# Row sums of attention: from additions on GpSimd to accumulating DMA, with a new order of steps

## What was changed

The tiles' sum over the key steps leaves GpSimd. `begin_sums` copies the four tiles of a unit's first step into `sums` with one plain DMA from SyncE's queue, and for each further step GpSimd issues two DMAs (`add_half`) that add two tiles each into `sums`. GpSimd folds the four tiles into one in the following unit's first step of its list (`fold`). The block-wise transpose and reduction of VectorE (`sum_groups`, written into the free half of `top`) stand in the fourth step, both halves of the output product in the second step, the q projection at the head of the fourth. The last unit's sums are turned by TensorE (`turn_last_sums`) and reduced from PSUM (`invert_last_sums`). Some buffers share room. The core of the diff:

```diff
     KPC = KT // CH
     U = NH * NB
     SUB, PV = 5, 6
-    STEPS = U * CH + 9
+    LAST_OUT = (U + 1) * CH + 3
...
 
+    def outputs(u, c):
+
+        if u == U + 1 and c < 2:
+            return (c,)
+        return (0, 1) if c == 1 and 3 <= u <= U else ()
...
             job(("q", *divmod(u + 1, NB)))
         if s < 3:
             job(("k", 0, s + 1))
         if u % NB == NB - 1 and u < U - 1:
             job(("k", u // NB + 1, c))
-        if c == 3 and 2 <= u < U + 2:
-            job(("out", u - 2, 0))
-        if c == 0 and 3 <= u < U + 3:
-            job(("out", u - 3, 1))
+        for half in outputs(u, c):
+            job(("out", u - 3, half))
+        if (u, c) == (U + 1, 2):
+            job(("sum", U - 1))
+        if s >= LAST_OUT:
+            job(("out", U - 1, s - LAST_OUT))
         g, pairs = values(s)
...
+            sums = sb("at_sums", [P, KPC, BT])
             acc = sb("at_acc", [P, BT])
+            bo = acc[:, 0:D]
+            group_sums = sb("at_group_sums", [P, KPC * TPB])
+            token_sums = sb("at_token_sums", [P, KPC * TPB])
             oT_hi, oT_lo = sb("at_oT_hi", [P, BT], F32R), sb("at_oT_lo", [P, BT], F32R)
             rsum = sb("at_rsum", [P, 2, TPB])
-            acc_turned = sb("at_acc_turned", [P, BT])
-            group_sums = sb("at_group_sums", [P, KPC * TPB])
-            token_sums = sb("at_token_sums", [P, KPC * TPB])
             psum_s = ps("at_psum_s", [P, KPC, BT])
             psum_o = ps("at_psum_o", [P, BT])
             psum_m = ps("at_psum_m", [P, BT])
...
+            def wait_sums(eng, u, c, half):
+                if c == 0:
+                    eng.wait_ge(sums_begun, 16 * (u + 1))
+                else:
+                    eng.wait_ge(sums_added[half], 16 * (u * (CH - 1) + c))
+
             def probabilities_read(eng, c):
                 eng.wait_ge(pv_done, (U - 2) * CH + c + 1)
...
+                    sp.dma_start(bo, w["at_bo"][0, :].partition_broadcast(P)).then_inc(loaded, 16)
                     load_v(sp, 0)
                     load_o(sp, 0)
+                    def begin_sums(u):
+                        sp.wait_ge(exp_done, 2 * u * CH + 2)
+                        if u >= 1:
+                            sp.wait_ge(folded, 2 * u)
+                        sp.dma_start(sums[:], prob[u % 2][:, 0:KPC, :]).then_inc(sums_begun, 16)
+
                     def move_sums(u):
                         sp.wait_ge(row_sums, 4 * u + 2)
-                        if u >= 1:
-                            sp.wait_ge(token_sums_loaded, 16 * u)
                         to = sum_rows.rearrange("(a i) (g t) -> i a g t", a=4, g=4)
                         for g in range(4):
                             sp.dma_start(to[:, :, g, :], group_sums[bass.ts(g, 32), :].rearrange("i (a t) -> i a t", a=4)
-                                         ).then_inc(group_sums_stored, 16)
-                        sp.wait_ge(group_sums_stored, 64 * (u + 1))
+                                         ).then_inc(sums_moved, 16)
+                        sp.wait_ge(sums_moved, 80 * u + 64)
                         if u >= 1:
                             sp.wait_ge(row_sums, 4 * u)
-                        sp.dma_start(token_sums[:], sum_rows).then_inc(token_sums_loaded, 16)
+                        sp.dma_start(token_sums[:], sum_rows).then_inc(sums_moved, 16)
 
                     for s in range(STEPS):
                         h, t = divmod(s, NB * CH)
                         if t == 3 and h + 1 < NH:
                             sp.wait_ge(w_ready, jobs["k", h, NB - 1] + 1)
                             load_qk(sp, 1, h + 1)
-                        if t == 9 and 1 <= h < NH:
...
                         last.then_inc(pv_done, 1)
 
+                    def turn_last_sums():
+                        key = ("sum", U - 1)
+                        claim(key)
+                        pe.wait_ge(folded, 2 * (U - 1) + 1)
+                        for t in range(TPB):
+                            last = nc.tensor.transpose(bank(key)[:, bass.ts(t, P)], acc[:, bass.ts(t, P)], ident[:])
...
+                        if c == 3 and u + 1 < U:
+                            project(0, *divmod(u + 1, NB))
                         if u < U:
                             score(u, c)
                         if c == 0 and 1 <= u <= U:
                             turn_top(u - 1)
-                        if c == 1 and u + 1 < U:
-                            project(0, *divmod(u + 1, NB))
                         if s < 3:
                             project(1, 0, s + 1)
                         if u % NB == NB - 1 and u < U - 1:
                             project(1, u // NB + 1, c)
-                        if c == 3 and u == U:
-                            project_out(u - 2, 0)
-                        if c == 0 and u == U + 1:
-                            project_out(u - 3, 1)
+                        if u == U + 1:
+                            for half in outputs(u, c):
+                                project_out(u - 3, half)
                         if 0 <= pu < U:
                             weigh(pu, pc)
                         if c == 0 and 1 <= u <= U:
                             spread_top(u - 1)
-                        if c == 3 and 2 <= u < U + 2 and u != U:
-                            project_out(u - 2, 0)
-                        if c == 0 and 3 <= u < U + 3 and u != U + 1:
-                            project_out(u - 3, 1)
+                        if u <= U:
+                            for half in outputs(u, c):
+                                project_out(u - 3, half)
+                        if (u, c) == (U + 1, 2):
+                            turn_last_sums()
+                        if s >= LAST_OUT:
+                            project_out(U - 1, s - LAST_OUT)
                         g, pairs = values(s)
                         for n in pairs:
                             project_v(g, n)
...
+                        if u >= 2:
+                            wait_sums(act, u - 2, c, half)
                         act.wait_ge(scored, n + 1)
...
                                 if half == 0:
                                     split_hi(eu, ec)
-                        if c == 1 and u + 1 < U:
-                            project_hi(0, *divmod(u + 1, NB))
+                            if c == 3 and half == 0 and u + 1 < U:
+                                project_hi(0, *divmod(u + 1, NB))
                         if s < 3:
...
@@ -1949,23 +1986,31 @@
                                                 ALU.max).then_inc(w_free, 1)
 
                     def sum_groups(u):
-
-                        dve.wait_ge(sum_ready, u + 1)
-                        nc.vector.transpose(acc_turned[:], acc[:]).then_inc(row_sums, 1)
+                        turned = top[:, (u + 1) % 2, :]
+                        dve.wait_ge(folded, 2 * (u + 1))
+                        nc.vector.transpose(turned, acc[:]).then_inc(row_sums, 1)
                         dve.wait_ge(row_sums, 4 * u + 1)
                         if u >= 1:
-                            dve.wait_ge(group_sums_stored, 64 * u)
+                            dve.wait_ge(sums_moved, 80 * (u - 1) + 64)
                         nc.vector.tensor_reduce(group_sums[:].rearrange("p (a t) -> p t a", a=4),
...
                         nc.vector.reciprocal(rsum[:, u % 2, :], rsum[:, u % 2, :]).then_inc(row_sums, 1)
 
+                    def invert_last_sums():
+                        key, u = ("sum", U - 1), U - 1
+                        dve.wait_ge(w_ready, jobs[key] + 1)
+                        nc.vector.tensor_reduce(rsum[:, u % 2, :], bank(key).rearrange("p (t k) -> p t k", t=TPB), AX.X,
+                                                ALU.add).then_inc(w_free, 1)
+                        dve.wait_ge(w_free, jobs[key] + 1)
+                        nc.vector.reciprocal(rsum[:, u % 2, :], rsum[:, u % 2, :]).then_inc(row_sums, 1)
...
+                        if c == 3 and 2 <= u < U + 1:
+                            sum_groups(u - 2)
                         if u < U:
                             largest(u, c, 0)
                         if c == 0 and 1 <= u <= U:
                             row_max(u - 1)
+                        if c == 3 and u + 1 < U:
+                            project_lo(0, *divmod(u + 1, NB))
                         if u < U:
                             largest(u, c, 1)
-                        if c == 1 and u + 1 < U:
-                            project_lo(0, *divmod(u + 1, NB))
                         if s < 3:
                             project_lo(1, 0, s + 1)
                         if u % NB == NB - 1 and u < U - 1:
                             project_lo(1, u // NB + 1, c)
-                        if c == 2 and 2 <= u < U + 2:
-                            sum_groups(u - 2)
-                        if c == 3 and 2 <= u < U + 2:
-                            invert_sums(u - 2)
```

(114 more changed lines are left out.)

14 lines of the change are left out of this document (5 added, 9 removed).

## The computation

```python
q = q.reshape(B, S, NUM_HEADS, HEAD_DIM)   # 1, 2048, 16, 128; k and v likewise
scores = jnp.einsum('bqhd,bkhd->bhqk', q, k) / jnp.sqrt(jnp.float32(HEAD_DIM))
attn = jax.nn.softmax(scores, axis=-1)
out = jnp.einsum('bhqk,bkhd->bqhd', attn, v).reshape(B, S, NUM_HEADS * HEAD_DIM)
return _mxfp4_matmul(out, wo_codes, wo_scales) + bo
```

## Baseline

| | |
|---|---|
| time, median of 3 | 2693.77 us (2691.39 to 2694.98) |
| the profiled execution | 2695.6 us, span 2693.8 us |
| PE busy | 2562.2 us, 95% of the span |
| DVE busy | 2153.8 us, 80% |
| ACT busy | 1669.6 us, 62% |
| POOL busy | 2180.4 us, 81% |
| mean granted TensorE clock | 0.988 of full speed |

### Profiler output for the unedited kernel

One profiled execution on the slowest core, in us unless ns is written; L12 is line 12 of the kernel. 1 busy time (PEld: TensorE's weight loads), 2 busy tenths in 40 slices (PEclk: granted clock), 3 DMA queues, 4 the chain that ended last, 5 costly groups with the idle time before them and its releaser, 6 DMA issues. The chain is left out here.

```text
span 2693.8 us, 32626 instructions
## 1 busy us (share of the span) xinstructions
PE 2562.2 (95%) x10837; PEld 1849.5 (69%) x10837; DVE 2153.8 (80%) x3080; ACT 1669.6 (62%) x1914; POOL 2180.4 (81%) x1109
## 2 busy tenths in 40 slices
PE   7986999799999999999999999999999999996998
PEld 2333776677777777777777777776777777764877
DVE  5767676588888888888888888888888888887365
ACT  2234232477767777776777677767767777775165
POOL 2543899299989998998899899889989998997466
PEclk9998999999999999999999999999999999998999
DMA  2002565100000000000000000000000000003721
GB/s 72 0 0 67 162 175 172 34 13 5 9 19 3 13 5 17 5 10 5 17 13 1 21 5 9 5 17 5 9 21 1 13 5 9 1 5 68 250 71 56
DMA packets 122488, 93.73 MB, mean 35 GB/s; under 512 B 55423, under 2 KB 110962, under 8 KB 122067
## 3 DMA queue, kind: packets, MB, share of 16 engines
q1 hardware_dynamic: 119346, 84.43, 11.1%
q0 software_dynamic: 2976, 7.22, 0.8%
HBM read 64.95 MB, written 27.56 MB: 34 GB/s over the span
## 5 line engine op out<-in xcount | busy, mean ns | idle before, releaser
L1940 DVE TENSOR_TENSOR at_top<-at_psum_s,at_top 128x512 f32<-128x512 f32 x960 | 662.0, 690 | 190.1 <-ACT at_prob L1847 166.9
L1847 ACT ACTIVATE at_prob<-at_psum_s 128x1024 f32<-128x1024 f32 x512 | 521.4, 1018 | 347.4 <-PE at_psum_s L883 347.4
L2079 POOL TENSOR_TENSOR at_p_lo<-at_prob,at_p_hi 128x1024 fp32r<-128x1024 f32 x256 | 616.3, 2408 | 4.7 <-PE at_psum_o L883 3.5
L1853 ACT ACTIVATE at_prob<-at_prob 128x1024 f32<-128x1024 f32 x512 | 538.5, 1052 | 109.0 <-DVE at_prob L1929 107.7
L1929 DVE TENSOR_TENSOR at_prob<-at_prob,at_psum_m 128x1024 f32<-128x1024 f32 x512 | 604.0, 1211 | 0.0
L2108 POOL TENSOR_TENSOR at_acc<-at_acc,at_prob 128x1024 f32<-128x1024 f32 x189 | 453.3, 2398 | 82.7 <-ACT at_prob L1853 71.1
L1772 PE MATMUL at_psum_o<-at_prob,at_v 128*128 128x512 f32 x1024 | 483.1, 594 | 7.6 <-issue 3.7
L2112 POOL TENSOR_TENSOR at_acc<-at_acc,at_prob 128x1024 f32<-128x1024 f32 x189 | 454.8, 2406 | 0.0
L881 PE MATMUL at_psum_s<-at_q_hi,sw_gate_up_hi 128*128 128x512 f32 x1024 | 402.6, 393 | 5.4 <-DVE sw_gate_up_lo L1921 5.4
L882 PE MATMUL at_psum_s<-at_q_lo,sw_gate_up_hi 128*128 128x512 f32 x1024 | 401.5, 392 | 0.0
L883 PE MATMUL at_psum_s<-at_q_hi,sw_gate_up_lo 128*128 128x512 f32 x1024 | 400.3, 391 | 0.0
(11 more groups left out here) (348 smaller groups left out, 4602.9 us busy)
## 6 DMA issues: line engine op xcount, KB each, us to landing
ef_gate_up<-in_ef_gate_up SPq DMA_DIRECT2D x8, 1024.0 KB, 13.3
at_wq_split<-lf_pieces SPq DMA_DIRECT2D x8, 512.0 KB, 2.9
at_wk_split<-lf_pieces SPq DMA_DIRECT2D x8, 512.0 KB, 3.4
at_wv_split<-lf_pieces SPq DMA_DIRECT2D x8, 512.0 KB, 3.0
at_wo_split<-lf_pieces SPq DMA_DIRECT2D x8, 512.0 KB, 3.7
at_sum_rows<-at_group_sums SPq DMA_DIRECT2D x256, 2.0 KB, 1.5
ef_down<-in_ef_down SPq DMA_DIRECT2D x8, 512.0 KB, 12.6
ef_rows_in<-ef_zeros SPq DMA_DIRECT2D x23, 128.5 KB, 6.8
```

The source lines that it names most:

```text
L1847: nc.scalar.activation(pair(u, c, half), psum_s[:, 2 * half:2 * half + 2, :], ACT.Copy).then_inc(kept, 1)
L1853: nc.scalar.activation(part, part, ACT.Exp, scale=SCALE).then_inc(exp_done, 1)
L1940: nc.vector.tensor_tensor(top[:, u % 2, :], psum_s[:, t, :], top[:, u % 2, :], ALU.max).then_inc(maxed, 1)
L2079: nc.gpsimd.tensor_tensor(p_lo[:, at, :], part, p_hi[:, at, :].bitcast(F32), ALU.subtract).then_inc(p_lo_ready, 1)
```

## Measured

Slower: a run takes 1.7% more time than it did.

The changed kernel takes 2740.23 us (median of 4 runs, 2737.83 to 2740.78) against 2694.38 us for the kernel before on the same chip: a ratio of 1.017 with a 95% interval of 1.0152 to 1.0188. It is slower, by about 46 us. The profiled execution has a span of 2736.0 us, 42 us more than before.

The account below looks back on a forecast made before the run. The prediction took TensorE to bound attention. It took 5 us for GpSimd's relief and more even steps plus 4 us at the end, 9 us in all, off 2693.8 us, giving 2685 us, between 2662 and 2716.

Parts of the forecast that it names:

- TensorE bounds attention, with about 18 us of idle time: In attention: TensorE is busy nearly throughout, its shown waits some 18 us over roughly 1900 us, and no matmuls go away.
- 5 us from the relief of GpSimd "and for the more even steps": In attention: less GpSimd work and more even steps recover 5 us, a part of TensorE's some 18 us of waits.
- GpSimd was to fall to about half: In attention: GpSimd, busy 367.17 us of 400, falls to about half as seven additions per block and head go.
- The DMAs fit into the step: In each attention block: the copy and six accumulations need 12 to 22 us of roughly 30, so the chain just fits.
- A pair was to land within 5 to 7 us: In each attention step: two half additions by DMA land within 5 to 7 us, inside a step of about 7.5 us.
- The strongest way to the other side: In attention: pairs take 8 us or more, GpSimd's split comes late, about 1 us per block, 2755 us; slower had chance 0.30.
- 4 us back at the end of attention: At the last block: row sums skip DRAM, transpose to reciprocal takes about 2 us instead of 6.4, giving 4 us back.

## Afterwards

### Why the prediction was wrong

**Main cause.** The kernel became slower by 46 us because of the new order of the steps, not because of the accumulating DMAs. With the order changed and the sums still added by GpSimd it took 2740.3 us, the time of the whole change (2740.2 us). Inside the order, the largest piece is the place of the two output halves at the end of TensorE's second step: their four scaled additions on VectorE (1.66 us) push the low part of the attention output back, and TensorE's value products of the third step must wait for it, in 40 of 64 units and for 32.6 us in all as shown. Letting VectorE make that low part ahead of one subtraction of 1.21 us brought the time from 2740.2 to 2709.4 us. In the kernel before, the same subtraction stood ahead of it and TensorE waited for the low part only twice, 2.9 us in all, so what is new ahead of it are the four additions. That they are the cause is read from the order of VectorE's work; moving the output halves back alone was not run. The next piece is the q projection in the fourth step, just ahead of the scores that need it: put back in the second, it brought 2709.4 to 2698.7 us. Together 42 of the 46 us. The remaining 4 us (ratio 1.0012, interval 1.0002 to 1.0021) stand, as far as the trace shows them, near the end of attention, where TensorE waits once for 5.8 us for GpSimd, which had waited 5.7 us for the last accumulating DMAs; that this one wait is all of it was not tested.

**TensorE bounds attention, with about 18 us of idle time.** Right, and it holds in both directions. It was the reason to expect little from relief; it should also have been the warning that any microsecond by which VectorE or ScalarE comes late at a hand-over can be paid in full. Before, TensorE idled some 4 us in 400, after it 9.5.

**5 us from the relief of GpSimd "and for the more even steps".** This is the step that failed. The prediction counted the moves of the output halves and the q projection as a gain, for the more even steps, and did not look at the deadlines on the other engines. They decide here: between the output halves and the value products TensorE had only 2.7 us of scores, and VectorE had 1.66 + 1.21 + 0.68 = 3.55 us to do, which could be added up from the diff and the durations of the profile before. The term was -5 us and came out at about +46 us. That the relief of GpSimd gives at most little was right: with the low part made first, 2178.5 us of busy GpSimd (sums by additions) and 1612.6 us (sums by DMA) gave the same 2709.4 us; with the q projection back in the second step the same comparison was not run. GpSimd was to fall to about half and fell to 60% (240.67 us of 400), because issuing the 378 accumulations kept it busy 330.4 us, which the prediction left out; as TensorE hardly waited for GpSimd, that cost nothing visible.

**The DMAs fit into the step.** Right in size: 3.1 us of all 16 engines were estimated for one accumulation of 512 KB at double cost, and the page after gives 39.7% of 16 engines over 2736 us for 378 of them and a little else, or 2.9 us each. (A plain copy of 1 MB took some 3.3 us, an estimate from the growth of the other queue's share, 11.1% of 2694 us before and 18.5% of 2736 us after, for 63 copies; so adding cost not quite twice a plain copy.) A pair was to land within 5 to 7 us. One accumulation took 5.3 us, and with the second issued 0.95 us later a pair takes about 6.2 us, an estimate from these two. By the Trainium skill ("DMA: Bandwidth & Descriptors", section "Anatomy of one DMA — SWDGE (gpsimd) path"), which gives about 2.0 us plus bytes over 436 GB/s for a DMA from GpSimd, a plain one of 512 KB would take about 3.2 us, an estimate by that page; the accumulations here, two in flight at a time, took 5.3 us, so the trace is above it.

**The strongest way to the other side** was that an accumulation pair takes 8 us and GpSimd's split comes late, at 2755 us. That the time came near it is luck, for this mechanism did not happen: TensorE waited 3.6 us in all for that split. What the accumulating DMAs do harm is something the prediction did not name, the small DMAs that carry the block sums. With the DMA sums in the old order, where VectorE reads them one step after they are sent, VectorE waited 171.6 us for them in 1700 us and the kernel took 2961.4 us, part of it at a lower granted clock (0.93 in one stretch against 1.00). In the new order VectorE reads them two steps after they are sent and did not wait for them between 600 and 2300 us. The later places of block sums and output halves need not cost anything themselves: with them kept, the low part made first and q back in the second step, the kernel with DMA sums took 2698.7 us. But nothing was won either, as the relief of GpSimd gave nothing that the runs show.

**4 us back at the end of attention.** The way itself got shorter as forecast, but the time did not come back. The last unit's sums took 6.33 us from VectorE's transpose to the end of the reciprocal before, through DRAM, and 2.03 us after, through TensorE, which is the "about 2 us" of the prediction. Start (us), duration and engine in the kernel before, then in the changed one:

```profile
2462.24 0.70 DVE L1954 STREAM_TRANSPOSE at_acc_turned<-at_acc 128x512 f32<-128x512 f32 x1
...
2468.39 0.18 DVE L1967 RECIPROCAL at_rsum<-at_rsum 128x4 f32<-128x4 f32 x1
2468.67 1.66 DVE L1983 SCALAR_TENSOR_TENSOR x_tok<-at_psum_w,at_rsum,x_tok 128x256 f32<-128x256 f32 x4
...
2506.33 1.09 PE L1812 MATMUL at_psum_w<-ident,at_acc 128*128 128x128 f32 x4 [10.94 <-DVE at_acc L2061]
...
2508.18 0.18 DVE L2012 RECIPROCAL at_rsum<-at_rsum 128x4 f32<-128x4 f32 x1
...
2509.45 1.40 DVE L85 BATCH_NORM_STATS2 bn_stats<-x_tok 128x6 f32<-128x256 f32 x4
...
2511.17 1.63 DVE L2028 SCALAR_TENSOR_TENSOR x_tok<-at_psum_w,at_rsum,x_tok 128x256 f32<-128x256 f32 x4
```

Before, VectorE did a low-part subtraction and the statistics of the next norm while the sums were on their way, and scaled the output 0.1 us after the reciprocal. Now the same work stands between the reciprocal and the scaling, 2.8 us, and the transposes begin 1.1 us later after the last unit's attention output than before. So 0.5 of the 4.3 us are left at the scaling. From the last attention output to the end of the span it is 241.4 us before and 240.6 us after.

### What to carry to other kernels

When one engine is busy 99% of the time, a piece moved between steps is judged by its deadlines, not by how even the load becomes: for each hand-over, add up what stands on the producing engine between the release and the result that is waited for, and compare it with what the bounding engine has to do meanwhile. Here 3.55 us against 2.7 us, with a wait in 40 of 64 units, was most of the loss, and a swap of two calls undid it. The same holds for a way made shorter, as at the end of attention: what the engine did while it waited still has to be done. And before work is moved to DMA, look at the small transfers that somebody waits for in order: the large ones may fit, and slow the small ones.

### What the runs showed of the hardware

In the changed kernel an accumulating DMA from SBUF to SBUF of 512 KB took 2.9 us of all 16 engines (39.7% of 2736 us for 378), 5.3 us from issue to landing in the median, and 0.95 us of GpSimd to issue. With such traffic a store of 2 KB took 2.4 to 4.3 us from issue to landing and a load of 8 KB 2.5 to 3.5 us (medians of the kernels with accumulating DMAs, where 59 to 71% of the DMA engines' time is taken), against 1.5 us and 1.6 to 1.7 us in the kernels without (4 to 5%). Four such stores and one load took 10.5 us from the first issue to their use in one place of the kernel with DMA sums in the old order, 4.0 us of it waiting; in the kernel before they were used after 5.6 us, without a wait. Matmuls on TensorE were not visibly slowed by DMA traffic of 147 GB/s: in the new order with the low part made first, the kernel took 2709.44 us with it and 2709.43 us without it, with intervals of some 9 us. And a wait of up to about 0.16 us, an estimate from a matmul's modelled duration (0.39 us) and the pitch of their starts (0.23 us), is hidden in TensorE's busy time.
